# Set-up of the packed weights: a buffer for each matrix, half of the scale products on GpSimd, and the first gate and up products ahead of the last transposes

**Profiler page.** One profiled execution on the slowest core, in us unless ns is written; L12 is line 12 of the kernel. 1 busy time (PEld: TensorE's weight loads), 2 busy tenths in 40 slices (PEclk: granted clock), 3 DMA queues, 4 the chain that ended last, 5 costly groups with the idle time before them and its releaser, 6 DMA issues. The chain is left out here.

```text
span 2163.7 us, 40276 instructions
## 1 busy us (share of the span) xinstructions
PE 2077.2 (96%) x14945; PEld 1535.4 (71%) x14945; DVE 1705.1 (79%) x2764; ACT 1428.2 (66%) x2490; POOL 1180.1 (55%) x1431
## 2 busy tenths in 40 slices
PE   5899998999968999999999999999999999999988
PEld 5788886877745777777777777777777777777667
DVE  8777776288848888888888888888888888888555
ACT  2343442333337888888888888888888888888543
POOL 1000003254426786877777878777778787777500
PEclk7899999999988999999999999999999999999999
DMA  4000008444441122212222121212121212121265
GB/s 122 1 1 1 0 1 170 109 159 175 183 177 40 55 66 65 70 61 68 67 61 69 58 72 61 69 60 75 52 78 50 80 55 75 55 75 51 89 217 177
DMA packets 118257, 171.60 MB, mean 79 GB/s; under 512 B 34096, under 2 KB 44720, under 8 KB 117936
## 3 DMA queue, kind: packets, MB, share of 16 engines
q1 hardware_dynamic: 101136, 150.16, 22.5%
q10 hardware_dynamic: 16928, 18.88, 2.8%
HBM read 111.25 MB, written 57.74 MB: 78 GB/s over the span
## 5 line engine op out<-in xcount | busy, mean ns | idle before, releaser
L1244 DVE TENSOR_REDUCE nmax<-ps 128x1 f32<-128x1024 f32 x512 | 624.2, 1219 | 201.0 <-PE ps L1124 201.0
L1195 ACT ACTIVATE pt<-ps 128x512 f32<-128x512 f32 x768 | 428.3, 596 | 199.3 <-PE ps L1135 199.2
L1150 PE MATMUL ps<-pt,v_nat 128*64 128x256 f32 x4096 | 498.3, 385 | 0.6 <-DVE o_t L1275 0.6
L1124 PE MATMUL ps<-k_hi,qa 64*128 64x512 f32 x2048 | 396.4, 423 | 23.6 <-POOL k_lo L1342 14.6
L1150 PEld LDWEIGHTS ps<-pt,v_nat 128*64 128x64 f32 x4096 | 271.8, 136 | 154.4 <-issue 43.8
L794 POOL TENSOR_TENSOR rope_ab<-rope_tu 128x1024 f32<-128x1024 f32 x40 | 95.7, 2396 | 439.4 <-DVE rope_tu L891 437.8
L1124 PEld LDWEIGHTS ps<-k_hi,qa 64*128 64x128 f32 x2048 | 195.7, 187 | 160.2 <-ACT prob_a L1187 43.7
L1187 ACT ACTIVATE prob_a<-ps,nmax 128x1024 f32<-128x1024 f32 x256 | 283.5, 1112 | 10.2 <-DVE wl L1247 9.7
L1187 ACT ACTIVATE prob_b<-ps,nmax 128x1024 f32<-128x1024 f32 x256 | 283.2, 1111 | 1.5 <-DVE wl L1247 0.2
L1135 PE MATMUL ps<-ident_sb,prob_b 128*128 128x128 f32 x2048 | 261.5, 279 | 0.0
L1135 PE MATMUL ps<-ident_sb,prob_a 128*128 128x128 f32 x2048 | 260.4, 279 | 0.8 <-ACT pt L1195 0.8
(11 more groups left out here) (147 smaller groups left out, 3496.5 us busy)
## 6 DMA issues: line engine op xcount, KB each, us to landing
qf<-q_scr SPq DMA_DIRECT2D x256, 128.0 KB, 2.8
q_scr<-rope_ab SPq DMA_DIRECT2D x32, 512.0 KB, 3.1
c_scr<-c_st ACTq DMA_DIRECT2D x32, 512.0 KB, 2.8
c_sb<-c_scr SPq DMA_DIRECT2D x64, 256.0 KB, 3.0
r_sb<-r_scr SPq DMA_DIRECT2D x128, 128.0 KB, 2.9
o_scr<-o_t SPq DMA_DIRECT2D x64, 256.0 KB, 2.0
o<-o_scr SPq DMA_DIRECT2D x64, 256.0 KB, 3.1
k_scr<-rope_ab SPq DMA_DIRECT2D x8, 512.0 KB, 7.5
```

What stands on the lines that cost most here:

```text
L1124: ins = pe.matmul(ps[:, 2 * (u % 2) + half, :], lhs, k_part[rows, b, :], start=(k < 2), stop=(k >= 4))
L1150: ins = pe.matmul(ps[D * h:D * h + D, 6, (q % 2) * 2 * P:(q % 2 + 1) * 2 * P], v_nat[b][:, cc, g], pt[q % 2][:, cc, h, :], start=(cc == 0) ...
L1195: act.activation(pt_view(v, half), t_view(v, half), ACT.Copy).then_inc(t_taken1[0] if half else t_taken0, 1)
L1244: dve.tensor_reduce(nmax[:, u % NU:u % NU + 1], src, X, ALU.max, negate=True).then_inc(max_done, 1)
```

**Starting point.**

| what | value |
|---|---|
| profiled execution, its own time | 2165.47 us |
| span of the profile | 2163.7 us |
| TensorE, share of the span busy | 96% |
| VectorE busy | 79% |
| GpSimd busy | 55% |
| set-up block, start to first MLP product | 76.70 us |
| VectorE busy in 24 to 32 us | 7.90 of 8.00 us, TensorE's granted clock 0.50 |
| the 24 gate and up products of the first two MLP steps | start 76.70 us, one each 0.227 us |

**Computes.**

```python
low = W_packed & 15
high = W_packed >> 4 & 15
idx = jnp.stack([low, high], axis=-1).reshape(N, -1)
vals = NVFP4_LUT[idx]
vals = vals.reshape(N, K // 32, 32) * scales[:, :, None]     # Wg, Wu: [2048, 256]; Wd: [256, 2048]
...
gate = jnp.einsum('th,nh->tn', xt, Wg)                       # xt: [2048 tokens, 256]
up = jnp.einsum('th,nh->tn', xt, Wu)
gelu = jnp.tanh(0.7978845608028654 * (gate + 0.044715 * gate ** 3)) * gate * 0.5 + gate * 0.5
out = jnp.einsum('tn,hn->th', gelu * up, Wd)
```

**Patch.** Each of the three matrices gets its own buffer of packed codes, so that the loads wait for nothing. Each half of the codes gets its own shifted and its own masked buffer. The scale product of half 1 goes to GpSimd, that of half 0 stays on VectorE, which unpacks half 1 first. TensorE computes the gate and up products of MLP steps 0 and 1 inside the set-up, before the transposes of the third matrix; those transposes then rotate over three PSUM banks (1, 6, 7) in place of seven, and the MLP block skips the two products.

```diff
+    gu_ready = sem("gu_ready")
+    EARLY = 2
...
+    def slot(t):
+        return 2 * ((t + 1) % 3)
+    def gate_up(pe, hi, lo, t):
+        n, cols = t % (F // P), slice(t // (F // P) * CH, (t // (F // P) + 1) * CH)
+        for m in range(2):
+            k = 0
+            for kt in range(KT):
+                w_i = 2 * n + kt
+                for wt, xt in three(kt, hi[m][:, w_i, :], lo[m][:, w_i, :], xh[:, kt, cols], xl[:, kt, cols]):
+                    ins = pe.matmul(ps[:, slot(t) + m, :], wt, xt, start=(k == 0), stop=(k == 5))
+                    k += 1
+        ins.then_inc(gu_ready, 1)
...
-            packed = room[:, 0, :].bitcast(I32)
-            moved = room[:, 1, :].bitcast(I32)
-            top = moved.bitcast(I16).rearrange("p (n two) -> p n two", two=2)[:, :, 1]
-            bits = room[:, 2, :].bitcast(I16)[:, 0:2048]
+            ahead = cut("ahead_sb", W_DOWN, [3, 2048], I32)
+            packed = [room[:, 0, :].bitcast(I32), ahead[:, 0], ahead[:, 1]]
+            moved = [room[:, 1, :].bitcast(I32), ahead[:, 2]]
+            top = [x.bitcast(I16).rearrange("p (n two) -> p n two", two=2)[:, :, 1] for x in moved]
+            bits = [room[:, 2, :].bitcast(I16)[:, 2048 * n:2048 * n + 2048] for n in range(2)]
...
-                return 1 + (8 * m + n) % 7
+                return 1 + (8 * m + n) % 7 if m < 2 else (1, 6, 7)[n % 3]
...
-                        sp.wait_ge(unpacked, 2 * m)
-                    sp.dma_start(packed.rearrange("p (n k) -> p n k", n=n), srcs[m][0]).then_inc(packed_in, 16)
+                    sp.dma_start(packed[m].rearrange("p (n k) -> p n k", n=n), srcs[m][0]).then_inc(packed_in[m], 16)
...
+            def scaled(eng, m, half):
+                eng.wait_ge(masked[half], m + 1)
+                if m:
+                    eng.wait_ge(w_turned, 8 * m)
+                else:
+                    eng.wait_ge(turned, 8)
+                eng.tensor_tensor(w[:, :, half].rearrange("p (s k) -> p s k", k=QB // 2),
+                                  bits[half].bitcast(F16).rearrange("p (s k) -> p s k", k=QB // 2),
+                                  scl[:, m, :].unsqueeze(2).broadcast_to([P, P, QB // 2]), ALU.mult).then_inc(w_ready[half], 1)
...
                 for m in range(3):
+                    codes(m, 1)
                     codes(m, 0)
                     if m:
                         for n in range(8):
                             split(m - 1, n)
-                    scaled(m, 0)
-                    codes(m, 1)
-                    scaled(m, 1)
+                    scaled(dve, m, 0)
...
             def _(pool):
+                scaled(pool, 0, 1)
                 for kt in range(KT):
...
+                for m in range(1, 3):
+                    scaled(pool, m, 1)
...
                     if m == 2:
                         ins.then_inc(z_ready, 1)
-                    pe.wait_ge(w_ready, 2 * m + 2)
+                        pe.wait_ge(w_lo_done, 16)
+                        for t in range(EARLY):
+                            gate_up(pe, hi, lo, t)
+                    for n in range(2):
+                        pe.wait_ge(w_ready[n], m + 1)
                     for n in range(8):
-                        if 8 * m + n >= 7:
+                        if m < 2 and 8 * m + n >= 7:
                             pe.wait_ge(w_lo_done, 8 * m + n - 6)
+                        if m == 2 and n >= 3:
+                            pe.wait_ge(w_lo_done, 8 * m + n - 2)
...
-                        if fresh:
+                        if fresh and t >= EARLY:
                             if have(3):
                                 pe.wait_ge(it_ready, t - 2)
-                            for m in range(2):
...
+                            gate_up(pe, hi, lo, t)
```

More of the change, by code:

```diff
@@ L171, in norm_and_weights @@
             zch = sem("z_chain", c)
-            packed_in = sem("packed_in", c)
+            packed_in = [sem(f"packed_in{m}", c) for m in range(3)]
             kv_scaled = sem("kv_scaled", c)
@@ L175, in norm_and_weights @@
             dch = sem("deq_chain", c)
-            unpacked = sem("unpacked", c)
-            w_ready = sem("w_ready", c)
+            unpacked = [sem(f"unpacked{n}", c) for n in range(2)]
+            masked = [sem(f"masked{n}", c) for n in range(2)]
+            w_ready = [sem(f"w_ready{n}", c) for n in range(2)]
             w_turned = sem("w_turned", c)
@@ L204, in _ @@
                             sp.dma_start(dst, srcs[k][1]).then_inc(scale_in, 16)
-                    else:
-                        sp.wait_ge(unpacked, 2 * m)
-                    sp.dma_start(packed.rearrange("p (n k) -> p n k", n=n), srcs[m][0]).then_inc(packed_in, 16)
+                    sp.dma_start(packed[m].rearrange("p (n k) -> p n k", n=n), srcs[m][0]).then_inc(packed_in[m], 16)
                     if m == 0:
@@ L239, in codes @@
                 def codes(m, half):
-                    if m == 0 and half == 0:
+                    if m == 0 and half == 1:
                         dve.wait_ge(scale_in, 48)
                         dc.link(dve.tensor_scalar(scl[:], scl[:], 16384.0, None, ALU.mult))
[L244 to L265, removed]
+                    if half == 1:
+                        dve.wait_ge(packed_in[m], 16)
+                    if m:
+                        dve.wait_ge(masked[half], m)
+                    dve.tensor_scalar(moved[half], packed[m], 28 - 4 * half, 3, ALU.logical_shift_left,
+                                      ALU.arith_shift_right).then_inc(unpacked[half], 1)
+                    dve.wait_ge(unpacked[half], m + 1)
+                    if m:
+                        dve.wait_ge(w_ready[half], m)
+                    dve.tensor_scalar(bits[half], top[half], -29184, None, ALU.bitwise_and).then_inc(masked[half], 1)
                 def split(m, n):
@@ L368, in mlp_phase @@
             il = cut("il_sb", W_IN + 2048, [4, CH], F32R)
-            gu_ready = sem("gu_ready", c)
             sq_ready = sem("sq_ready", c)
@@ L394, in steps_of @@
                 return run
-            def slot(t):
-                return 2 * (t % 3)
             with nc.Block() as blk:
@@ L426, in step @@
                         t = tc * NT + n
-                        if fresh:
-                            cols = slice(tc * CH, (tc + 1) * CH)
+                        if fresh and t >= EARLY:
                             if have(3):
                                 pe.wait_ge(it_ready, t - 2)
-                            for m in range(2):
[L433 to L439, removed]
+                            gate_up(pe, hi, lo, t)
                         if have(LAGD):
```

**Outcome.** The kernel needs nearly the same time, 0.35% less.

The changed kernel takes 2159.9 us (median of 7 runs, 2157.79 to 2160.7) against 2167.43 us for the kernel before (7 runs of it beside these): a ratio of 0.9965, 95% interval 0.9955 to 0.9975. That is 7.5 us, or 0.35%, faster. The profiled execution took 2159.67 us, with a span of 2157.9 us.

The account below looks back on a forecast made before the run. The prediction took TensorE to wait for VectorE's scale products in the set-up and to bound the steady state. Gains of 5.7 us (earlier MLP opening) and 4.3 (fill), less 1, gave 2158.3 us, range 2153.5 to 2163.5.

Parts of the forecast that it names:

- The first matrix gains nothing: Set-up: the first matrix's transposes, at 37.00 us straight behind other TensorE work without a wait, would gain nothing.
- The second matrix starts 4.6 us earlier, as GpSimd sets the end: Set-up: GpSimd's product needs about 4.8 us from 42.5, so the second matrix's transposes start near 47.5 instead of 52.16.
- The early products fill a gap, and the MLP block opens 5.7 us earlier: Set-up before the third matrix's transposes: 24 products (5.4 us) fill TensorE's gap; MLP opens near 71 instead of 76.70.
- the forecast 62: Set-up: the time in us near which TensorE would start the last transposes, those of the third matrix.
- Half clock: Early products in the set-up: a risk that half clock there costs 5.4 us and leaves a small gain.
- The fill of the MLP is 4.3 us shorter: MLP opening to step 3: step 3 waits only for step 0's elementwise chain, 4.6 us instead of 8.88.
- 1 us off for VectorE and GpSimd slowing each other: Allowance on the whole gain: 1 us deducted for the two engines slowing each other.
- the 10 of the sum: Set-up and MLP fill together: 10 us gained, 5.7 from the earlier opening and 4.3 from the shorter fill.
- The strongest rival, GpSimd at 15.8 us a product: Set-up: GpSimd at its strided-difference rate makes `w` about 5, 14, 20 us late; near 2182 us; slower had 0.05.

**Why the prediction came true, and where its sum was off.**

**The outcome.** The forecast was 2158.3 us, 9 us faster; measured were 7.5 us (2159.9 against 2167.43), inside the range. The main cause is that VectorE's unpacking of the 4-bit weights, which TensorE waited for, was shortened: with the new buffers and GpSimd's half of the scale products but no early products, the kernel took 2159.52 us, 0.9965 of the kernel before (0.9953 to 0.9978), the ratio of the whole change. The buffers and the early loads alone gave 0.9977 (0.9967 to 0.9987): VectorE had idled 2.77 and 1.63 us for packed codes that could be loaded only when the one buffer was free, and no longer does. What GpSimd's half adds to that the times don't resolve.

**The first matrix gains nothing.** Right. Its transposes start at 36.05 us straight behind TensorE's other work. They did meet a new stop later, 1.23 us for a bank: VectorE now unpacks both halves of the second matrix before it subtracts for the first, and began to subtract at 41.30 us, 1 us later than before.

**The second matrix starts 4.6 us earlier, as GpSimd sets the end.** Mis-sized, and the wrong engine: it was 3.44 us (48.72 against 52.16). GpSimd needed 3.67 us, not the estimated 4.8, and was done at 46.51; VectorE's half ended at 48.66. VectorE had been late since one of its masks took 4.58 us instead of 1.23 beside GpSimd's first product. The prediction also gave VectorE one product and nothing else after 42.5 us; it left out the eight subtractions for the first matrix, which stood ahead of that product from 41.30 to 46.17 us.

**The early products fill a gap, and the MLP block opens 5.7 us earlier.** This is the step that failed: it opened 1.66 us earlier, at 75.04 and not near 71. The scale products of the third matrix were complete at 60.7 us, and without early products its transposes could start at 60.59, after an idle time of only 2.56 us. The early products ran from 58.30 to 65.52: 7.2 us, not 5.4, with a granted clock of 0.76 over that stretch. So the last transposes started at 65.52, 3.5 us behind the forecast 62: 1.2 us from the second matrix, 1.8 from the clock, the rest from the gate products and transposes between. The other 0.5 us lies behind: from there to the opening it took 9.52 us, not 9. The three banks had been priced rightly, at 7 to 8 us for the transposes; they took 7.84 (65.52 to 73.36), with two stops of 0.54 and 1.56 us for a bank, the second while VectorE did the arithmetic of a small gate between two subtractions. Little of that reaches the opening, which waits for VectorE's last subtraction: it came 8.59 us after the start of the transposes with seven banks, and 8.62 us with three, in the kernel with the early products and the old unpacking, where the granted clock was 1.00; here it was 0.54 over the last 16 transposes (69.70 to 73.40). Half clock stood in the prediction only as a risk, of 5.4 us.

**The fill of the MLP is 4.3 us shorter.** Right in size: from the opening to step 3, the first step that waits for the elementwise chain of step 0, it took 4.19 us instead of 8.88, 4.69 us less. But it is no gain of its own. With the early products taken out, the block opened 5.86 us earlier and the fill took its 8.88 us again, so that step 3 came 1.17 us earlier than with them (0.76 us when both are counted from VectorE's first unpacking instruction). By the prediction's own numbers the products overran the gap, which closed at 58.5 us and not at 62; it counted the shorter fill in full all the same, and didn't ask when the block would open without them. What they are worth follows the idle time that they meet: alone, in the old unpacking with its wait of 5.37 us, they gave 0.9981 (0.9972 to 0.9990); in the new one nothing that the times show.

**1 us off for VectorE and GpSimd slowing each other.** Too little in the set-up, where one mask alone lost 3.35 us (4.58 - 1.23), and not to be seen in the time: with both scale products on VectorE and all else as changed, the kernel took 2159.62 us, the ratio again 0.9965. GpSimd's half shortens a wait that the early products fill anyway; only without them does it bring step 3 forward by more, 2.35 us counted from VectorE's first unpacking instruction (57.11 to 54.76).

**That the total came near is partly luck.** The terms to step 3 came to 6.35 us rather than the 10 of the sum. Another 1.5 us appeared by the end of the MLP, mostly where 18 last down products ran at a granted clock of 1.00 rather than 0.79; the cause of that clock was not tested. By the end of the two profiled executions 5.8 us were left, while the medians differ by 7.5. And the early products, which were to bring a good part of the gain, brought none beside the whole of the new unpacking.

**The strongest rival, GpSimd at 15.8 us a product.** Refuted by the rows: 4.59, 3.67 and 3.68 us.

**What to carry to other kernels.**

Two measures that work on the same idle time don't add: price each one in the kernel that already has the other, by the wait that is then left. Work moved ahead of a wait is free only up to the length of that wait, at the clock granted there and with the buffers that it holds counted in; here 24 products of 7.2 us went into 2.56 us of idle time and took four of the seven banks from the work behind them, though the banks cost little, since that work's end hung on another engine. A shorter fill in one stage is checked against the start of that stage, at a common milestone behind both (here the fourth step of the MLP, step 3).

**What the runs showed of the hardware.**

VectorE's mask on int16 took 1.23 us alone and 4.58 us when it was issued during a GpSimd product: it began at 27.75, the product ended at 31.25, the mask at 32.33, 1.08 us later, so it seems to have stood still until GpSimd was done. In the other direction that GpSimd product took 4.59 us instead of 3.67, while a VectorE shift ran for its first 1.06 us. VectorE's eight subtractions that read PSUM (41.30 to 46.17 us) took the same 4.87 us beside GpSimd's second product as they take with GpSimd idle. Beside GpSimd's four short differences (31.21 to 39.04 us, some 2 us each) a mask took 1.65 us, so that they cost it far less than the one long product did. The Trainium skill, "SBUF — State Buffer", section "Who interferes with whom", says that the two engines share a pair of ports which one instruction holds for its whole length, and that a VectorE instruction with at most one input in SBUF, outside the fast modes, isn't touched by it. The trace agrees on both points: 4.58 against 1.23 us for the mask, 4.87 us for the subtractions either way.

GpSimd multiplied 2048 float16 columns by a broadcast scale in 3.67 us, 1.8 ns a column, faster than the 2.34 ns a column of its float32 products (2395 ns for 1024). Beside it VectorE needs 2.24 us for the same half (4.48 for two): if both begin at once, splitting such a product in halves leaves GpSimd the last to finish; here VectorE was last, since other work held it back.
